# The output stage's weight loads, issued from ScalarE's queue instead of SyncE's

### What does this kernel compute?

```python
xn = _layernorm(x)
proj = einsum('bld,od->blo', xn, W_in)               # 1024 -> x_s, z (2048 each), B, C (16 each), dt (64)
x_s, z, B_s, C_s, dt = split(proj)
x_s = silu(causal_conv4(x_s) + conv_b)
dt = softplus(dt @ W_dt.T + b_dt)
h[t] = exp(dt[t] * A) * h[t-1] + dt[t] * B_s[t] * x_s[t]   # 2048 channels x 16 states
y = (einsum('bdn,bn->bd', h, C_s) + x_s * D) * silu(z)
out = _layernorm(xn + y @ W_out.T)
result = x + out + (xn @ CB.T) * (SCB / 127) + bias
```

### Which lines change?

The helper `wo_load` becomes a function of the issuing engine. The six loads at the end of the first window stay on SyncE. All others, 144 of 512 KB, are issued by ScalarE, in the odd step of a pair at n = 0, 2, 7, 8, 9, 10, each behind ScalarE's `dA` of that n. Before, two of the six stood in the even step at n = 13 and 15 and four in the odd step at n = 1, 4, 6, 8 (in the last two steps of a window: all six in the odd step, at n = 3, 4, 5, 7, 8, 9).

```diff
+        def wo_load(eng, l):
+
+            if l >= len(wo_loads):
+                return
+            unit, slot, use = wo_loads[l]
+            if use is None:
+                eng.wait_ge(qWS, 16 * 12)
+            else:
+                eng.wait_ge(pOU, use + 1)
+            src = h_WoU[unit].rearrange("p (k o) -> p k o", o=512)
+            eng.dma_start(out=wo[slot][:], in_=src).then_inc(qWO[slot], 16)
+
...
-                    if q is not None and q % 2 == 0 and n in (13, 15) and not crowded(s):
-                        wo_load(6 + 3 * q + (n - 13) // 2)
-                    if q is not None and q % 2 == 1 and n in (1, 4, 6, 8) and not crowded(s):
-                        wo_load(6 + 3 * (q - 1) + {1: 2, 4: 3, 6: 4, 8: 5}[n])
-                    if q is not None and q % 2 == 1 and n in (3, 4, 5, 7, 8, 9) and crowded(s):
-                        wo_load(6 + 3 * (q - 1) + {3: 0, 4: 1, 5: 2, 7: 3, 8: 4, 9: 5}[n])
                     if s == NJ - 1 and n in (5, 7, 9, 11, 13, 15):
-                        wo_load((n - 5) // 2)
+                        wo_load(sync, (n - 5) // 2)
...
+                    odd = s < NSTEP and o_step(s) is not None and o_step(s) % 2 == 1
+                    if odd and n in (0, 2, 7, 8, 9, 10):
+                        wo_load(scalar, 6 + 3 * (o_step(s) - 1) + (0, 2, 7, 8, 9, 10).index(n))
```

More of the change, by code:

```diff
@@ L330, in cbc_load @@
                 sync.dma_start(out=Cbc[:, k, :], in_=src).then_inc(qCB, 16)
[L332 to L342, removed]
             def turn_h(g):
```

### Where does the old version spend its time?

The page is one execution under the profiler, slowest core; times in us unless marked ns, Lnnn a source line. Parts: engine busy times, 40 slices in busy tenths (PEclk is TensorE's granted clock), DMA queues, the critical chain, the costliest instruction groups (busy, mean ns, idle before and its releaser), DMA issues.

```text
span 2732.6 us, 62121 instructions; the slowest of 8 cores (2710.7 to 2732.6 us)
## 1 busy us (share of the span) xinstructions
PE 2185.7 (80%) x20096; PEld 1432.6 (52%) x20096; DVE 2431.4 (89%) x1530; ACT 2079.7 (76%) x2538; POOL 1750.7 (64%) x1368
## 2 busy tenths in 40 slices
PE   2687778777688888888778888888878988888868
PEld 1354555555455555555545555555545555555533
DVE  1597898999989999999989999999899999999956
ACT  4576787777778888887768888888867888888822
POOL 0644555544767677666797777676697677776642
PEclk9888998999899999999999999999989999999989
DMA  6589999978999999999989999999989889998874
GB/s 140 95 140 162 159 169 143 168 134 130 205 191 185 186 188 180 188 200 175 221 163 170 194 202 190 186 199 180 172 178 187 179 179 191 182 187 171 164 184 126
DMA packets 1113450, 474.24 MB, mean 174 GB/s; under 512 B 1049584, under 2 KB 1049840, under 8 KB 1112944
## 3 DMA queue, kind: packets, MB, share of 16 engines
q1 hardware_dynamic: 1090640, 394.17, 78.2%
q0 software_dynamic: 22496, 76.10, 11.8%
HBM read 207.74 MB, written 57.44 MB: 97 GB/s over the span
## 4 chain that ended last, share of the span: by engine, by line
PE 28%; DVE 17%; issue 16%; DMA 14%; POOL 12%; ACT 9%; SPq 2%; DVEq 0%; ACTq 0%; POOLq 0%
DVE hb L962 16%; PE pM_t L558 10%; PE pX_b L521 5%; POOL hb L1078 4%; PE pY_t L541 3%; DMA xres<-x 3%; PE pM_t L641 3%; DMA hT_c<-hb 2%; DMA hT_b<-hb 2%; DMA hT_a<-hb 2%; PE pX_a L521 2%; SPq L350 2%; DMA hT_d<-hb 2%; ACT dA_d L820 1%; POOL rr L1200 1%
## 5 line engine op out<-in xcount | busy, mean ns | idle before, releaser
L1078 POOL TENSOR_TENSOR hb<-hb,Cbc 128x1024 bf16<-128x1024 bf16 x256 | 550.2, 2149 | 431.4 <-DVE carry L969 346.1
L962 DVE TENSOR_TENSOR_SCAN hb<-dA_a,carry,pX_a 128x1024 bf16<-128x1024 f32 x192 | 446.4, 2325 | 41.2 <-DMA hT_a<-hb 21.1
L962 DVE TENSOR_TENSOR_SCAN hb<-dA_c,carry,pX_a 128x1024 bf16<-128x1024 f32 x192 | 447.3, 2330 | 28.9 <-PE pX_a L521 13.5
L962 DVE TENSOR_TENSOR_SCAN hb<-dA_b,carry,pX_b 128x1024 bf16<-128x1024 f32 x192 | 448.1, 2334 | 26.8 <-ACT dA_b L820 12.8
L962 DVE TENSOR_TENSOR_SCAN hb<-dA_d,carry,pX_b 128x1024 bf16<-128x1024 f32 x192 | 447.7, 2332 | 8.7 <-ACT dA_d L820 8.4
L558 PE MATMUL pM_t<-xnT,wx 128*128 128x512 bf16 x1024 | 285.9, 417 | 6.2 <-DMA wx<-Wx 3.4
L558 PE MATMUL pM_t<-xnT,wz 128*128 128x512 bf16 x1024 | 270.9, 400 | 0.9 <-ACT ff L835 0.9
L521 PE MATMUL pX_b<-BD,dtuT_b 128*128 128x128 bf16 x2048 | 170.9, 231 | 100.0 <-DVE hb L962 98.6
L521 PE MATMUL pX_b<-BD,dtuT_a 128*128 128x128 bf16 x2048 | 165.4, 227 | 104.6 <-DVE hb L962 103.4
L521 PE MATMUL pX_a<-BD,dtuT_b 128*128 128x128 bf16 x2048 | 166.5, 228 | 84.8 <-DVE hb L962 82.6
L521 PE MATMUL pX_a<-BD,dtuT_a 128*128 128x128 bf16 x2048 | 160.3, 222 | 73.6 <-DVE hb L962 63.2
(11 more groups left out here) (209 smaller groups left out, 5506.1 us busy)
## 6 DMA issues: line engine op xcount, KB each, us to landing
ygt<-h_yg SPq DMA_DIRECT2D x28, 512.0 KB, 5.6
xres<-x POOLq DMA_DIRECT2D x28, 512.0 KB, 6.4
wo_a<-h_WoU SPq DMA_DIRECT2D x25, 512.0 KB, 5.3
wo_b<-h_WoU SPq DMA_DIRECT2D x25, 512.0 KB, 5.1
wo_c<-h_WoU SPq DMA_DIRECT2D x25, 512.0 KB, 4.6
wo_d<-h_WoU SPq DMA_DIRECT2D x25, 512.0 KB, 5.0
wo_e<-h_WoU SPq DMA_DIRECT2D x25, 512.0 KB, 4.9
wo_f<-h_WoU SPq DMA_DIRECT2D x25, 512.0 KB, 5.4
```

Source lines behind the costliest of these rows:

```text
L962: vector.tensor_tensor_scan(out=hb[:, hb_of(g), :], data0=dA[g % NE][:], data1=pXt[g % 2][:], initial=first, op0=ALU.mult, op1=ALU.add).th ...
L1078: gpsimd.tensor_tensor(out=h, in0=h, in1=Cbc[:, k, :], op=ALU.mult).then_inc(gH, 1)
```

### How fast was the old version?

| what | value |
|---|---|
| time, median of 2 runs | 2742.25 us (2735.29 to 2749.21) |
| the profiled execution: time, span | 2734.54 us, 2732.6 us |
| VectorE (DVE) busy | 2431.4 us, 89% |
| TensorE (PE) busy | 2185.7 us, 80% |
| ScalarE (ACT) busy | 2079.7 us, 76% |
| GpSimd (POOL) busy | 1750.7 us, 64% |
| DMA share and rate, 760 to 1400 us | 0.98, 187 GB/s |
| packets of the hardware queues, share of 16 engines | 78.2% |

### What did the forecast say?

In steps with an output stage VectorE's scans were taken to set the pace, stopped by late DMA transposes (79.8 us). Terms -15 + 12 + 38 - 15 = +20 us gave 2762 us, range 2705 to 2825 us.

### What happened to the run time?

The kernel now needs 4.4% more time.

The changed kernel takes 2867.74 us (median of 11 runs), the kernel before 2747.31 us beside it (10 runs). The ratio is 1.044, with a 95% interval of 1.040 to 1.048, so the change costs 4.4%, about 120 us. (The ratios of this document leave disturbed runs out, so they can differ from the quotient of two medians.)

What follows compares the result with a forecast made beforehand.

Steps and rivals of the forecast that it cites:

- The forecast's sign: Whole kernel: the change was claimed to make it slower, by +20 us in sum.
- the thing that would stall: Steps with an output stage: VectorE's scans stopped by late DMA transposes, 79.8 us over the span before the change.
- the price of the burst: Four loads packed into four successive states: 24 x 1.6 = 38 us, before 15 us given back in the even step.
- a stall of 4.00 us already seen: Scan wait beside two 512 KB loads and a 6.46 us transpose issue; one fifth, 0.8 us, priced one more load.
- a ScalarE held by a full queue: ScalarE during the packed loads: claimed to cost as much again as the one more load, 0.8 us.
- Taking 144 issues out of SyncE's stream: SyncE's stream: removing 144 issues of about 0.51 us lets transposes leave earlier, claimed gain 15 us.
- the rival case: Loads in another queue remove most of 79.8 us of transpose waits: about 2685 us; chance of over 2% faster 0.10.
- ScalarE's own cost: ScalarE in odd steps: 144 added issues, mostly hidden by four buffers of decays, 0.5 us a pair, 12 us.
- the even step's end: End of the even step, emptier without its loads: claimed to give back 15 us.

### Why was the prediction wrong?

The prediction was 2762 us, 2705 to 2825; the kernel takes 2867.74 us, 4.4% more than before. The forecast's sign, +20 us, was right, and so was the thing that would stall, VectorE waiting for transposes by DMA. The size was not: about +120 us was measured, and the waits for transposes alone grew from 79.8 to 215.8 us.

**The main cause.** The output stage's weight loads delay the transposes that VectorE's scans wait for, for two reasons that act together. The last four of a pair's six loads now leave within about 6 us instead of about 16, and they leave from a queue beside the transposes' own. With all loads back on SyncE but sent nearly at the new moments (the four over about 7 us, one scan later) the kernel took 1.015 times the time before. With the loads left on ScalarE but spread out, over 18 to 39 us, it took 1.016, against 1.001 with SyncE at almost the same moments, so the queue by itself costs 1.5%. Together they cost 4.4%: undoing the moments gives back 2.8, undoing the queue 2.9. Multiplied, 1.015 and 1.016 give 1.031; the remaining 1.2% belongs to the two together, and is only just more than the intervals allow (about 0.9% when put together), in runs that undo neither half exactly.

**What the prediction took as the price of the burst failed, and it is the step that decided.** It took one more load in the crowd as a fifth of a stall of 4.00 us already seen, 0.8 us a pair, and as much again for a ScalarE held by a full queue: 38 us in all. Measured were 140 us in the odd steps of the profiled executions (976 to 1117 us), 5.9 us a pair. A stall doesn't grow by a load's share. With all six on SyncE and the four late ones over about 11 us nothing was lost (1.000), over 7 us 1.5%, and over 1.6 us 3.7%. (In the run over 11 us the loads also left up to four scans later, and how much that helped is open.) The likely reason is in the program. A transpose leaves when its scan ends, and three more scans of 2.35 us run before the one that waits for it, so by estimate about 7 us are free, and lateness beyond them is paid in full. The traces bear this out: of the 288 transposes in the odd steps 5 took over 10 us from issue to landing before and 39 after, while the median stayed at 4.5 us.

The 4.00 us stall was itself misread. The prediction put it beside the issue at 1273.37 that held SyncE's stream for 6.46 us, but the row of the stalled scan names another transpose, `hT_c`, issued before that, between two weight loads (1265.17 and 1269.15):

```profile
1267.83 1.22 SPq L350 DMA_TRANSPOSE hT_c<-hb  x1
```

It landed 10.5 us after its issue. What stops the scan is the time of the transfer, and the long issue behind it is another sign of the same crowding.

**The queue was counted as a gain.** Taking 144 issues out of SyncE's stream was put at -15 us, and the rival case, by which most of the 79.8 us of transpose waits would go with the loads in another queue, at 2685 us. The two runs with the loads spread out say the reverse: 1.016 from ScalarE against 1.001 from SyncE, 1.5% slower. The Trainium skill, "DMA: Bandwidth & Descriptors", section "Issuing engines are not separate DMA queues", states that starting DMAs from several engines only saves the issuing time; the measurement agrees that nothing is gained, and differs in that something is lost. The same page, section "Queues, rings and completion order", says that SyncE and ScalarE each have a ring on the same 16 DMA engines and that an engine takes turns between them packet by packet. That fits what is seen here, a transpose issued before the loads and held up by them (issued at 1036.95, a scan waits for it until 1055.03). But a transpose also lands late when all share SyncE's queue (the one issued at 1267.83 above), and no run isolates the taking of turns, so it stays an explanation and is not shown.

**ScalarE's own cost was overpriced.** 12 us were set for ScalarE being slowed by 144 issues of 0.51 us. The issues took 0.33 us as a rule, ScalarE was busy as before (2078.9 against 2079.7 us), and VectorE's waits for decays stayed near 35 us (15.2 + 13.9 + 6.4 us before, 15.3 + 11.1 + 8.5 after). It was SyncE that was held, with transpose issues of up to 8.55 us in the fourth pair, where 1.22 us is usual. And the even step's end gave nothing back, against 15 us set for it: the first two loads still leave beside scans 13 to 15, since ScalarE's n = 0 and 2 of the odd step come that early, and the even steps last 905 us together in both kernels.

### What carries over to other kernels?

Judge a load's place by the moment at which it leaves in the trace and not by its index in the program: moving it to an engine that runs ahead changes both its moment and its distance to its neighbours. Where short transfers that something waits for share the DMA engines with bulk loads, as the transposes do here, try the bulk loads in the same instruction stream and between them; the stream's order then spaces the loads (over 11 us that cost nothing here). The same stream alone is no protection: four loads in a row in it cost 3.7%. When DMA engines read as busy about all the time, price a burst by the slack of the transfers that it delays (by estimate about 7 us here), not by the bytes that it moves.

### What did the runs show of the hardware that had not been expected?

- ScalarE's DMA issues ran up to 3.7 us ahead of the activations in front of them in the program. In the fourth pair the load of n = 9 leaves at 1037.91, and the decay of n = 9, which stands in front of it, starts at 1040.20. They took 0.33 us as a rule (1.48 at most, 0.73 the next longest), against 0.51 us on SyncE, although the DMA share was above 1 (1.11 over 30 us).
- The same bytes from a second hardware queue, at almost the same moments, cost 1.5% of this kernel (1.016 against 1.001).
- In the bunched stretch the DMA engines stayed as busy (share 1.11 against 1.06) and moved 165 GB/s instead of 229. The burst alone does not do that: with the four loads in a row in SyncE's queue the engines moved 304 GB/s in the 10 us around them:

```profile
1040.00:1050.00 10.00, 6.47 (x55) 4.17 (x54) 8.65 (x6) 9.26 (x11) 8.83 (x8) 0.83 1.01 304
```

- In a long stall TensorE's granted clock fell, and the first work behind the stall ran at the lower level. TensorE stood idle for 9.43 us until 1055.08, waiting to sum a late transpose, and the clock fell within that time:

```profile
1048.00:1050.00 2.00, 0.00 (x0) 0.00 (x0) 0.00 (x0) 0.00 (x0) 1.86 (x2) 1.00 1.15 229
...
1052.00:1054.00 2.00, 0.00 (x0) 0.00 (x0) 0.00 (x0) 0.00 (x0) 0.00 (x0) 0.50 1.49 103
...
1058.00:1060.00 2.00, 2.00 (x10) 0.81 (x8) 0.00 (x0) 0.00 (x0) 0.00 (x0) 0.50 1.24 142
```

  These rows are the kernel after in 2 us pieces: the granted clock (third number from the end) is 1.00, that is 2.4 GHz, and then 0.50, 1.2 GHz, still so when TensorE is busy again. Over the span its busy time rose from 2185.7 to 2215.2 us. No run shows that this cost the kernel time: VectorE's longer waits for transposes, 136.0 us, are by themselves as long as the growth of the span.
